# Attention over 16 images: the first group of O by key tile, one block buffer for four row buffers

### What does this kernel compute?

```python
def reference(x, gamma, beta, wq, bq, wk, bk, wv, bv, wp, bp):   # x: 16 x 512 x 32 x 32, float32
    xn = group_norm(x, gamma, beta)                              # 32 groups, eps 1e-6
    q = conv1x1(xn, wq, bq).reshape(B, C, H * W)
    k = conv1x1(xn, wk, bk).reshape(B, C, H * W)
    v = conv1x1(xn, wv, bv).reshape(B, C, H * W)
    energy = einsum('bci,bcj->bij', q, k) * C ** -0.5            # 1024 x 1024 for each image
    attn = softmax(energy, axis=-1)
    out = einsum('bij,bcj->bci', attn, v).reshape(B, C, H, W)
    return conv1x1(out, wp, bp) + x
```

### What does the change do?

- `o_by_chunk(b, 0)` becomes `o_by_key(b, 0)`: the key tile is the outer loop, so all four channel chunks finish at the end of the group. It waits for four lower halves of V at its start, and for tile j at key tile j from the fifth on. `o_by_chunk` (now only for the last group of the last image) loses its reordered step.
- `res` grows from two to four row buffers, so all four image rows of group 0 are loaded early and stored without reloading in between.
- `blocks_out` shrinks from two blocks to one: a transpose waits for the stores of the row before it, not of the row before that.
- In `finish`, VectorE's results of group 0 come behind the centring, x splits, sums and raw T of the next image, where they were spread among them.

```diff
@@ -91,9 +91,9 @@
         x_in = sb("x_in", [P, KC, N])
         prob = sb("prob", [P, 2, N])
         blocks_in = sb("blocks_in", [P, 2, N])
-        blocks_out = sb("blocks_out", [P, 2, N])
-
-        res = sb("res", [P, 2, HN])
+        blocks_out = sb("blocks_out", [P, N])
+
+        res = sb("res", [P, KC, HN])
         s1_buf = sb("s1_buf", [P, HN])
         s125_buf = sb("s125_buf", [P, HN])
 
@@ -139,9 +139,9 @@
         s_wv = [sem(f"s_wv{k}") for k in range(KC)]
         s_wpt = [sem(f"s_wpt{k}") for k in range(KC)]
         s_x = [sem(f"s_x{k}") for k in range(KC)]
-        s_res_a = [sem(f"s_res_a{g}") for g in range(2)]
+        s_res_a = [sem(f"s_res_a{g}") for g in range(KC)]
         s_res_b = [sem(f"s_res_b{g}") for g in range(KC)]
-        s_out_a = [sem(f"s_out_a{g}") for g in range(2)]
+        s_out_a = [sem(f"s_out_a{g}") for g in range(KC)]
         s_out_b = sem("s_out_b")
         s_spill = sem("s_spill")
         s_fetch = sem("s_fetch")
@@ -274,7 +274,7 @@
                 return res[:, kk, :]
             if name in ("W11", "W22"):
                 n = ("W11", "W22").index(name)
-                return blocks_out[:, 0, n * HN:(n + 1) * HN] if kk else (s1_buf, s125_buf)[n][:]
+                return blocks_out[:, n * HN:(n + 1) * HN] if kk else (s1_buf, s125_buf)[n][:]
             return half_of(blocks_in if kk else prob, ("S1", "S3", "S2", "S4").index(name))
 
         def g_raw(name):
@@ -312,7 +312,7 @@
         def _(sp):
             def spill(b, n):
                 sp.wait_ge(s_blocks, NT * b + n + 1)
-                blocks = blocks_out[:, n % 2, :].rearrange("p (r t a) -> p r t a", r=NQ, t=NT)
+                blocks = blocks_out[:].rearrange("p (r t a) -> p r t a", r=NQ, t=NT)
                 for q in range(NQ):
                     sp.dma_start(scratch[tile_of(n), :, :, q, :].rearrange("r b e -> b r e"),
                                  blocks[q * Q:(q + 1) * Q, :, :, :].rearrange("b r t a -> b r (t a)")
@@ -328,13 +328,13 @@
             def load_a(b, g):
                 if g < 2:
                     sp.wait_ge(s_e21, PAIRS * b + PAIRS)
-                else:
-                    sp.wait_ge(s_out_a[g % 2], 16 * (2 * b + 1))
-                sp.dma_start(by_half(res[:, g % 2, :]), group_rows(x, b, g, 0)).then_inc(s_res_a[g % 2], 16)
+                elif not at_start(b):
+                    sp.wait_ge(s_out_a[g], 16 * b)
+                sp.dma_start(by_half(res[:, g, :]), group_rows(x, b, g, 0)).then_inc(s_res_a[g], 16)
 
             def store_a(b, g):
                 sp.wait_ge(s_res, 2 * KC * b + g + 1)
-                sp.dma_start(group_rows(out, b, g, 0), by_half(res[:, g % 2, :])).then_inc(s_out_a[g % 2], 16)
+                sp.dma_start(group_rows(out, b, g, 0), by_half(res[:, g, :])).then_inc(s_out_a[g], 16)
 
             def load_b(b, g):
                 if g == 0:
@@ -362,8 +362,8 @@
                     sp.dma_start(ms_lo[:].bitcast(F32), m_dram[1]).then_inc(s_mload, 16)
                 for n in range(NT):
                     if n == NT - 1:
-                        load_a(b, 0)
-                        load_a(b, 1)
+                        for g in range(KC):
+                            load_a(b, g)
                     spill(b, n)
                     fetch(b, n)
                 if has_next:
@@ -374,12 +374,8 @@
                     sp.dma_start(ms_lo[:].bitcast(F32), sums_dram[1]).then_inc(s_sload, 16)
                 for g in range(KC):
                     load_b(b, g)
-                store_a(b, 0)
-                load_a(b, 2)
-                store_a(b, 1)
-                load_a(b, 3)
-                store_a(b, 2)
-                store_a(b, 3)
+                for g in range(KC):
+                    store_a(b, g)
                 for g in range(KC):
                     store_b(b, g)
 
@@ -398,8 +394,8 @@
             with nc.sync.Fori(1, B - 1) as b:
                 body(b, True)
             body(B - 1, False)
-            for g in range(2):
-                sp.wait_ge(s_out_a[g], 16 * 2 * B)
+            for g in range(KC):
+                sp.wait_ge(s_out_a[g], 16 * B)
             sp.wait_ge(s_out_b, 16 * KC * B)
 
 
@@ -556,25 +552,24 @@
             def o_by_chunk(b, grp):
 
                 pe.wait_ge(s_ptlo, NT * b + HT * grp + HT)
-                steps = [(g, j) for g in range(KC) for j in range(NT)]
-                steps.remove((0, NT - 1))
-                steps.insert(2 * (NT - 1), (0, NT - 1))
-                for g, j in steps:
-                    if grp == 0 and g == 0:
-                        pe.wait_ge(s_vlo, NT * b + j + 1)
-                    last = o_step(grp, g, j)
-                    if j == NT - 1:
-                        last.then_inc(s_o, 1)
+                for g in range(KC):
+                    for j in range(NT):
+                        last = o_step(grp, g, j)
+                    last.then_inc(s_o, 1)
 
             def o_by_key(b, grp):
 
                 pe.wait_ge(s_ptlo, NT * b + HT * grp + HT)
                 for j in range(NT):
+                    if grp == 0 and j == 0:
+                        pe.wait_ge(s_vlo, NT * b + KC)
+                    elif grp == 0 and j >= KC:
+                        pe.wait_ge(s_vlo, NT * b + j + 1)
                     for g in range(KC):
                         last = o_step(grp, g, j)
                         if j == NT - 1:
                             last.then_inc(s_o, 1)
-                    if j < NT - 1:
+                    if grp == 1 and j < NT - 1:
                         last.then_inc(s_vfree, 1)
 
             def first_u(half, chunk):
@@ -610,7 +605,7 @@
                     first_scores(n)
                 for j in range(NT):
                     v_turn(0, j)
-                o_by_chunk(0, 0)
+                o_by_key(0, 0)
                 o_by_key(0, 1)
                 for n in s_prod:
                     pe.sem_inc(s_prod[n], PAIRS)
@@ -660,7 +655,7 @@
                 p4(b, PAIRS - 1)
                 for j in range(2, NT):
                     v_turn(b, j)
-                o_by_chunk(b, 0)
+                o_by_key(b, 0)
                 if has_next:
                     o_by_key(b, 1)
                 else:
@@ -698,7 +693,7 @@
 
                 act.wait_ge(s_up[product], KH * b - KH + kk + 1)
                 if name == "W21":
-                    act.wait_ge(s_out_a[kk], 16 * 2 * b)
+                    act.wait_ge(s_out_a[kk], 16 * b)
                 nc.scalar.activation(raw_of(name, kk), ps[:, 4 * kk + bank, :], ACT.Identity,
                                      bias=u_bias[:, kk + KH * half:kk + KH * half + 1]).then_inc(made, 1)
 
@@ -1139,10 +1134,10 @@
                                         ALU.mult).then_inc(s_scaled, 1)
 
             def transpose_blocks(b, n):
-                if not (at_start(b) and n < 2):
-                    dve.wait_ge(s_spill, 16 * NQ * (NT * b + n - 1))
+                if not (at_start(b) and n == 0):
+                    dve.wait_ge(s_spill, 16 * NQ * (NT * b + n))
                 dve.wait_ge(s_scaled, NT * b + n + 1)
-                nc.vector.transpose(blocks_out[:, n % 2, :].rearrange("p (q t a) -> p t q a", q=NQ, t=NT),
+                nc.vector.transpose(blocks_out[:].rearrange("p (q t a) -> p t q a", q=NQ, t=NT),
                                     prob[:, n % 2, :].rearrange("p (t q a) -> p t q a", q=NQ, a=Q)
                                     ).then_inc(s_blocks, 1)
 
@@ -1159,8 +1154,8 @@
             def result(b, grp, g):
                 dve.wait_ge(s_o, 2 * KC * b + KC * grp + g + 1)
                 if grp == 0:
-                    dve.wait_ge(s_res_a[g % 2], 16 * (2 * b + g // 2 + 1))
-                    rows = res[:, g % 2, :]
+                    dve.wait_ge(s_res_a[g], 16 * (b + 1))
+                    rows = res[:, g, :]
                 else:
                     dve.wait_ge(s_res_b[g], 16 * (b + 1))
                     rows = res_b(g)
@@ -1196,23 +1191,19 @@
 
             def finish(b, has_next):
 
-                result(b, 0, 0)
                 if has_next:
                     centre(b + 1)
-                result(b, 0, 1)
-                if has_next:
                     for k in range(KC):
                         split_x(b + 1, k)
-                result(b, 0, 2)
-                if has_next:
                     for k in range(KC):
-                        add_kdot(b + 1, k, blocks_out[:, 0, :])
-                result(b, 0, 3)
-                if has_next:
-                    image_sums(b + 1, blocks_out[:, 0, :])
+                        add_kdot(b + 1, k, blocks_out[:])
+                    image_sums(b + 1, blocks_out[:])
                     for name in RIGHT:
                         for kk in range(KH):
                             raw_t(b + 1, kk, name)
+                for g in range(KC):
+                    result(b, 0, g)
+                if has_next:
                     for name in ("T1", "T3", "T2"):
                         for kk in range(KH):
```

### What did one profiled run look like?

One profiled execution on the slowest core, in us unless ns is written; L12 is line 12 of the kernel. 1 busy time (PEld: TensorE's weight loads), 2 busy tenths in 40 slices (PEclk: granted clock), 3 DMA queues, 4 the chain that ended last, 5 costly groups with the idle time before them and its releaser, 6 DMA issues.

```text
span 2003.8 us, 26887 instructions
## 1 busy us (share of the span) xinstructions
PE 1997.3 (100%) x8766; PEld 1645.4 (82%) x8766; DVE 1608.5 (80%) x2844; ACT 786.1 (39%) x1207; POOL 20.8 (1%) x41
## 2 busy tenths in 40 slices
PE   9999999999999999999999999999999999999999
PEld 6888888888888888888888888888888888888887
DVE  7787888878888788787878888788887888878872
ACT  3234435244352443425334253443434434244340
POOL 0000000000000000000000000000000000000000
PEclk9999999999999999999999999999999999999999
DMA  4452634436254463534625445263443625446243
GB/s 168 162 195 105 220 117 157 157 126 223 94 172 138 145 216 120 156 132 150 205 110 179 148 135 187 105 220 115 151 163 124 222 95 171 140 144 218 79 150 103
DMA packets 182697, 306.58 MB, mean 153 GB/s; under 512 B 16784, under 2 KB 147856, under 8 KB 174480
## 3 DMA queue, kind: packets, MB, share of 16 engines
q1 hardware_dynamic: 181232, 303.12, 44.9%
q10 hardware_dynamic: 1440, 3.15, 0.4%
HBM read 201.34 MB, written 104.86 MB: 153 GB/s over the span
## 4 chain that ended last, share of the span: by engine, by line
PE 99%; ACTq 0%; DVE 0%; ACT 0%; issue 0%
PE ps L429 33%; PE ps L431 33%; PE ps L430 33%; PE ps L684 1%; ACTq L872 0%; ACTq L868 0%; DVE tv_lo L1338 0%; ACT L876 0%; ACTq L870 0%; DVE blocks_in L1168 0%; ACT tv_hi L876 0%
## 5 line engine op out<-in xcount | busy, mean ns | idle before, releaser
L429 PE MATMUL ps<-up_hi,tv_hi 128*128 128x512 f32 x1024 | 398.3, 389 | 0.0
L430 PE MATMUL ps<-up_lo,tv_hi 128*128 128x512 f32 x1024 | 398.3, 389 | 0.0
L431 PE MATMUL ps<-up_hi,tv_lo 128*128 128x512 f32 x1024 | 398.3, 389 | 0.0
L769 ACT ACTIVATE up_hi<-blocks_in 128x1024 fp32r<-128x1024 f32 x128 | 135.7, 1060 | 271.0 <-DMA blocks_in<-scratch 270.9
L430 PEld LDWEIGHTS ps<-up_lo,tv_hi 128*128 128x128 f32 x1024 | 192.2, 188 | 40.0
L431 PEld LDWEIGHTS ps<-up_hi,tv_lo 128*128 128x128 f32 x1024 | 192.2, 188 | 39.9
L429 PEld LDWEIGHTS ps<-up_hi,tv_hi 128*128 128x128 f32 x1024 | 192.2, 188 | 39.8
L789 ACT ACTIVATE tv_hi<-x_in 128x512 fp32r<-128x512 f32 x120 | 75.4, 633 | 318.2 <-DVE x_in L964 197.7
L429 PE MATMUL ps<-ms_hi,x_hi 128*128 128x512 f32 x512 | 199.2, 389 | 0.0
L430 PE MATMUL ps<-ms_lo,x_hi 128*128 128x512 f32 x512 | 199.2, 389 | 0.0
L431 PE MATMUL ps<-ms_hi,x_lo 128*128 128x512 f32 x512 | 199.2, 389 | 0.0
(11 more groups left out here) (171 smaller groups left out, 3369.6 us busy)
## 6 DMA issues: line engine op xcount, KB each, us to landing
scratch<-blocks_out SPq DMA_DIRECT2D x512, 128.0 KB, 3.4
blocks_in<-scratch SPq DMA_DIRECT2D x128, 512.0 KB, 3.7
x_in<-x SPq DMA_DIRECT2D x62, 512.0 KB, 5.0
res<-x SPq DMA_DIRECT2D x64, 256.0 KB, 3.6
blocks_in<-x SPq DMA_DIRECT2D x64, 256.0 KB, 3.7
out<-res SPq DMA_DIRECT2D x64, 256.0 KB, 2.6
out<-blocks_in SPq DMA_DIRECT2D x64, 256.0 KB, 2.5
ms_hi<-sum_parts SPq DMA_DIRECT2D x15, 1024.0 KB, 5.5
```

The costliest lines, as they stand in the source:

```text
L429: nc.tensor.matmul(acc, left_hi, right_hi, start=start, stop=False, skip_group_check=adds)
L430: nc.tensor.matmul(acc, left_hi, right_lo, start=False, stop=False, skip_group_check=adds)
L431: return nc.tensor.matmul(acc, left_lo, right_hi, start=False, stop=stop, skip_group_check=adds)
L769: nc.scalar.activation(pt_tile(up_hi, n), fetched(n), ACT.Copy).then_inc(s_pthi, 1)
```

### How long did it take before?

| | before |
|---|---|
| time, median of 3 runs | 2005.34 us (2005.11 to 2005.67) |
| time of the profiled execution | 2005.62 us |
| its span | 2003.8 us |
| TensorE (PE) busy | 1997.3 us (100%), 8766 matmuls |
| VectorE (DVE) busy | 1608.5 us (80%) |
| ScalarE (ACT) busy | 786.1 us (39%) |
| mean ns of one block transpose (L1145), of one exponential (L759) | 1243, 1111 |
| waits of the block transposes for the spills, in all | 4.9 us, 2 times |

### What was predicted before the run?

The prediction took TensorE to bound the kernel, busy for 1997.3 of 2003.8 us. Its terms summed to 0 us on TensorE, giving 2005.6 us as likeliest, with a range of 2003 to 2016 us.

### Faster or slower?

About level: a run takes 0.15% more time than it did.

| | before | after |
|---|---|---|
| time, median of 21 runs each | 2005.55 us (2005.11 to 2006.28) | 2008.62 us (2006.47 to 2010.5) |
| ratio after / before, 95% interval | | 1.0015 [1.0009, 1.0021] |
| time and span of the profiled execution | 2005.62, 2003.8 us | 2009.23, 2007.4 us |
| waits of the block transposes for the spills, in all | 4.9 us, 2 times | 98.1 us, 68 times |

The account below looks back on a forecast made before the run.

Parts of the forecast that it names:

- nothing can be won: Whole kernel: TensorE is busy for 1997.3 of 2003.8 us, so hardly any gain; only whether the change makes it wait.
- a row takes 5.3 to 5.5 us with one buffer: Block transposes, middle image: transpose (1.25 us) falls between fetch and stores; sixth at 1082.6 us, fifth V tile keeps 1.6 us slack.
- The strongest way to slower: Stores keep taking 4.8 us, a row costs 6.1; fifth V tile waits 0.5 to 1 us in 15 images: 2015 us.
- the lower half of the fourth V tile is ready before O starts: Start of O, middle image: eighth transpose ends near 1096.3 us, V's fourth split near 1097, O starts at about 1099.
- VectorE runs some 3 us late into the next image: Passage to the next image: VectorE some 3 us late, but the T splits there had over 6 us.
- The sum, 0 us on TensorE: Whole kernel: the change was to add 0 us to TensorE's time.
- the key order costs nothing of itself and loosens what O asks of V: First group of O: same 8766 matmuls; four lower halves of V at start, others at steps 16 to 28, not 4 to 14.
- moving the results adds no work: VectorE: putting the group's four results behind the next image's preparation adds no work.
- the likeliest case, within 0.2%: Whole kernel: time stays within 0.2%, chance 0.62, against slower 0.34 and faster 0.04; likeliest 2005.6 us.

### Why the prediction held, and what it missed

The change made the kernel slower by 3.1 us (2005.55 to 2008.62 us, ratio 1.0015 [1.0009, 1.0021]). The main cause is the single buffer for transposed blocks: with a second one borrowed from two empty row buffers, and key order, four row buffers and moved results kept, the kernel took 2005.98 us beside 2006.03 us for the kernel before, and all the new gaps of TensorE were gone. Point by point:

- That nothing can be won, and that the only question is whether TensorE waits: right. It is busy for 99.7% of the span before (1997.3 of 2003.8 us), and no variant that was run was measurably faster.
- That a row takes 5.3 to 5.5 us with one buffer, so that in an image from the middle the sixth transpose comes at 1082.6 us and 1.6 us of slack are left before the fifth V tile: right. Measured, on the same time scale, 1082.5 us and 1.5 us of slack. The four stores took 4.1 to 4.2 us until the next fetch once they started 1.3 to 1.4 us behind the last one, not the 4.8 us of the kernel before, where they started 0.5 us behind it. The strongest way to slower, rows of 6.1 us and a V tile that waits 0.5 to 1 us in each of 15 images (2015 us), therefore did not come: no V tile of these images waits in the profiled execution. Its price was also too high by its own steps: rows of 6.1 us put the sixth transpose at 1084.4 us and the end of the exponential at 1088.4 us, so a V tile due at 1088.3 us would wait 0.1 to 0.2 us.
- That the lower half of the fourth V tile is ready before O starts: right for the image looked at (ready at about 1099.8 us, O at 1102.3 us in the changed kernel), wrong for image 0.
- That VectorE runs some 3 us late into the next image, whose splits of T had over 6 us, so that nothing waits there: the size was fair (2.0 us late, in image 8, at GpSimd's root, with which the preparation goes on after the statistics), the place was not the tight one. The tight one is the fifth product of U, which has 0.4 us behind ScalarE's copy in the kernel before already. TensorE waits there 1.55 us in image 1 of the changed kernel, and 0.36 us in image 8 of the kernel with the second buffer in image 0 alone.
- The sum, 0 us on TensorE: this is the step that missed. It was worked out from one image in the middle and taken for all 16. In image 0 the first row's stores are done only at 81.5 us, behind other stores of 2 MB (that these are what holds them up is read from the order of the queue, and no run moved them). With two buffers the second transpose runs at 75.35 us meanwhile; with one it waits 6.4 us. That lateness costs 1.3 us at the start of O in image 0 (the fourth lower half of V is ready at 119.72 us, TensorE was at 118.6 us), 1.55 us in U and 0.42 us in the scores of image 1, 3.3 us in all. With the second buffer in image 0 alone the kernel took 2006.76 us, 0.7 us over before (ratio 1.0004 [0.9995, 1.0013]), though the transposes of the other images still waited 90 us. So most of the loss comes from image 0.
- That the key order costs nothing of itself and loosens what O asks of V: right, and it is worth something here. The kernel before with one block buffer and its chunk order took 2010.71 us, 4.7 us more than before; the whole change, which has the same buffer, costs 3.1 us. These are two measurements on different occasions; on the same one, the changed kernel with two row loads moved, single buffer kept, took 2008.83 us, 1.9 us less than the chunk order. The key order came with the moved results and four row buffers, so how the 1.6 to 1.9 us divide was not shown.
- That moving the results adds no work: right. It lengthens VectorE's wait for GpSimd's root from 12.2 to 21.9 us over 16 images, but so it does in the kernel with the second buffer, which is as fast as before.
- The range of 2003 to 2016 us and the likeliest case, within 0.2%, held, but the time given, 2005.6 us, was 3 us low. A range of 13 us holds almost any outcome here, and the 0.15% that was lost came by a way that the sum had at nothing, so that it stayed within 0.2% is in part luck. The trace of the kernel before already showed the place: in image 0 two transposes wait for spills (2.9 and 2.0 us) even with two buffers, and they are the only two in the whole run.

The four row loads ahead of the last stores are not the cause: with two of them moved behind the last fetch, and the single buffer kept, the kernel took 2008.83 us. The single buffer in images 1 to 15 costs something too: with the second one in image 0 alone the kernel took 0.8 us more than with it in all images (2006.76 and 2005.98 us, same occasion, 9 of 11 runs above the slowest of the other), and its profiled execution shows gaps of 0.67 us in image 1 and 0.36 us in image 8. The wider spread of the changed kernel (4 us, against 1.2 us for the kernel before beside it and 2.3 us on the second occasion) fits waits that end with a store's landing and now reach TensorE, but what varies from run to run was not looked at.

### What carries over to other kernels?

Taking one of two buffers away puts the full turn of its stores (issue, landing, and whatever stands ahead of them in the queue) between two uses, so compare that turn with the spacing of the rows and then with the slack of the bottleneck. Do it for the first iteration too: its order of work differs, other transfers stand ahead, and lateness there runs on into the next one. Take the slack at every place where the bottleneck depends on the late work, not at the first one only: here it was 1.5 us at the V tile and 0.4 us at the next image's U stage. A buffer that is empty for part of a stage (here two row buffers) can serve as the second one at no cost in memory.

### What did the runs show of the hardware?

The time from the first of four 128 KB stores to the fetch that waits for all four differs, in the image from the middle, with how closely they follow a 512 KB fetch: 4.7 to 4.9 us when they start 0.5 us after it, 4.0 to 4.2 us when they start 1.3 to 1.4 us after it, and 3.6 us when they start 3.1 us after it or no fetch stands before them. That the distance is the cause was not tested apart, and it is not the only one: in image 0 of the changed kernel stores that start 1.3 us after the fetch take 5.2, 6.5 and 5.0 us (from 82.82, 89.26 and 112.88 us). Issuing the four takes 1.8 to 2.2 us of that; in the changed kernel the last is issued at 1065.41 + 2.22 = 1067.63 us and all have landed at 1069.54 us, 1.9 us later.

VectorE's row in the image from the middle took 5.4 us and not the 6.1 us that the old 4.8 us would give, so the single buffer gave part of its price back. That this is because fewer transfers lay over each other is an explanation, not shown.

The Trainium skill, DMA: Bandwidth & Descriptors, section "Anatomy of one DMA — SWDGE (gpsimd) path", puts the fixed cost of a transfer issued by GpSimd at about 2.0 us, most of it the receipt from the memory written. These transfers are issued by SyncE; their 1.9 us are of that size, and no run here shows what they consist of.
